# Window attention on six buffers, and a query stage that computes outputs one batch ahead

### Which function is being tuned?

```python
sh_msa, sc_msa, g_msa, sh_mca, sc_mca, g_mca, sh_mlp, sc_mlp, g_mlp = split(silu(mod) @ w_ada + b_ada)
h = _ln(x) * (1 + sc_msa) + sh_msa
h = _self_attn(h, w_qkv, b_qkv, w_so, b_so)        # softmax(q k^T / sqrt(D)) v in windows of 128
x = x + h * g_msa
h = _ln(x) * (1 + sc_mca) + sh_mca
h = _topk_cross_attn(h, context, w_q, b_q, w_kv, b_kv, w_co, b_co)   # TOPK = 16
x = x + h * g_mca
h = _ln(x) * (1 + sc_mlp) + sh_mlp
h = _swiglu(h, w_m1, b_m1, w_m2, b_m2)             # silu(a) * b @ w_m2 + b_m2
x = x + h * g_mlp
```

### What was edited?

- Self-attention has six sets of buffers instead of four. The load of group g + 6 is issued once the last shifted product of group g is done, ahead of the wait for its output. The constant rows of `K` for sets 2 to 5 and the ones of `VO` are now written by GpSimd.
- The bias rows are computed during group 8 instead of before group 0. GpSimd adds them to `xs` within groups 12 to 15 instead of after the last group. The quotient of batch 2 moves from the end of self-attention to the start of the query stage.
- `wso`, `wco`, `wq` and `bq` are loaded once, at the start of self-attention, and `wso` and `wq` lie in the buffer that `wm2` fills later.
- In the query stage output(b + 1) stands ahead of queries(b), on TensorE and VectorE alike; GpSimd takes the normalisation of batch 1 and the quotient of batch 3 ahead of the split of batch 0; the inverses of batch 3 are stored and fetched before the first stores of queries.

The diff, without context that does not matter, the declarations of semaphores, and three counts of `s_wl` that fall from 64 to 48:

```diff
@@ -632,6 +632,11 @@
                for b in range(B)]
+        wm2 = sbuf(top, "wm2", [P, HC, C])
+        wco = sbuf(top, "wco", [P, KC, C])
+        bq = sbuf(top, "bq", [P, KC])
+        wso, wq = wm2[:, 0:KC, :], wm2[:, KC:2 * KC, :]
+        s_wq = sem(top, "s_wq")
         s_den, s_dsum, s_inv, s_rec, s_oU, s_oR, s_divided = (sem(top, n) for n in (
@@ -670,7 +675,9 @@
             LOADS = 7
-            NS = 4
+            NS = 6
+            GB = HEADS // G
+            ROWS_AT = 2 * GB
             Q = [sbuf(s, f"Q{k}", [P, G * L], BF16) for k in range(NS)]
@@ -681,7 +688,7 @@
             gb = sbuf(s, "gb", [P, C])
-            wo = [sbuf(s, f"wo{z}", [P, KC, C]) for z in range(2)]
+            wo = [wso, wco]
             bv = [sbuf(s, f"bv{z}", [P, KC]) for z in range(2)]
@@ -717,26 +724,29 @@
                 def body(g, k, i, left):
-                    b = i - 1
-                    if k == 0 and i:
+                    b = g // GB - 1
+                    if left == NS:
+                        sp.wait_ge(s_b, at(G * (g + 1)))
+                        sp.wait_ge(s_vo, at(g + 1))
+                        sp.sem_inc(s_held, 1)
+                        load(g + NS, k)
+                    if g % GB == 0 and g:
                         for y in range(2):
-                            sp.wait_ge(s_st[y], at(16 * (HEADS // G // 2) * i))
+                            sp.wait_ge(s_st[y], at(16 * (GB // 2) * (b + 1)))
                         sp.wait_ge(s_divided, at(b))
                         sp.sem_inc(s_held, 1)
-                        fetch_denominators(sp, den[:, 0, :], os_d[b * HEADS:i * HEADS, 1, 0, :])
+                        fetch_denominators(sp, den[:, 0, :], os_d[b * HEADS:(b + 1) * HEADS, 1, 0, :])
                         fetch_sums(sp, oU, os_d[:, 0, :, :], b * HEADS, s_oU)
...
                                  ).then_inc(s_st[g % 2], 16)
-                    if left == NS:
-                        load(g + NS, k)
-                    if k == 1 and i:
+                    if g % GB == 1 and g > GB:
                         store_inverses(sp, b)
-                    if k == 2 and i:
+                    if g % GB == 2 and g > GB:
                         fetch_inverses(sp, b)
-                    if i == 2:
-                        load_keys(sp, k, k)
+                    if 2 * GB <= g < 3 * GB:
+                        load_keys(sp, g - 2 * GB, g - 2 * GB)
                 for k in range(NS):
@@ -744,6 +754,8 @@
                     sp.dma_start(bo[z][:, :], row(r)).then_inc(s_wo, 16)
+                sp.dma_start(wq[:, :, :], w_q.rearrange("(k p) n -> p k n", p=P)).then_inc(s_wq, 16)
+                sp.dma_start(bq[:, :], column(b_q), allow_slow_non_contiguous=True).then_inc(s_wq, 16)
                 groups(sp, body)
@@ -753,6 +765,8 @@
                     pool.wait_ge(s_ld[k], at(16 * LOADS * (i + 1)))
+                    if i:
+                        pool.wait_ge(s_pv, at(g - NS + 1))
                     pool.sem_inc(s_held, 1)
@@ -769,27 +783,31 @@
                     front(g, k, i, left)
-                    if i == 1:
-                        nc.gpsimd.memset(VX[k][:, :, HD:2 * HD], 1.0).then_inc(s_minus, 1)
-                        pool.wait_ge(s_minus, at(2 * k + 1))
-                        nc.gpsimd.memset(KX[k][KROWS:P, :], -1.0).then_inc(s_minus, 1)
-                        pool.wait_ge(s_minus, at(2 * k + 2))
-                    if k == 1 and i >= 2:
-                        quotient(i - 2)
-
-                pool.wait_ge(s_set, at(2 * NS))
+                    if g < NS - 2:
+                        pool.wait_ge(s_chain, at(4 * (g + 1)))
+                        nc.gpsimd.memset(K[g + 2][KROWS:P, :], -1.0).then_inc(s_kset, 1)
+                        pool.wait_ge(s_kset, at(g + 1))
+                    if GB <= g < 2 * GB:
+                        n = g - GB
+                        nc.gpsimd.memset(VX[n][:, :, HD:2 * HD], 1.0).then_inc(s_minus, 1)
+                        pool.wait_ge(s_minus, at(2 * n + 1))
+                        nc.gpsimd.memset(KX[n][KROWS:P, :], -1.0).then_inc(s_minus, 1)
+                        pool.wait_ge(s_minus, at(2 * n + 2))
+                    if g % GB == 1 and g >= 2 * GB:
+                        quotient(g // GB - 2)
+                    if g >= 3 * GB:
+                        pool.wait_ge(s_br, at(2))
+                        add_bias(pool, gb, g - 3 * GB, 0)
+
+                for k in range(NS):
+                    nc.gpsimd.memset(VO[k][:, :, HD:2 * HD], 1.0).then_inc(s_vone, 1)
                 groups(pool, body)
-                quotient(B - 2)
                 pool.wait_ge(s_minus, at(2 * SLOTS))
-                pool.wait_ge(s_br, at(2))
-                for b in range(B):
-                    add_bias(pool, gb, b, 0)
             @block.vector
             def _(dve):
-                for k in range(NS):
+                for k in range(2):
                     nc.vector.memset(K[k][KROWS:P, :], -1.0).then_inc(s_set, 1)
-                    nc.vector.memset(VO[k][:, :, HD:2 * HD], 1.0).then_inc(s_set, 1)
                 def maxima_into_q(g, k):
@@ -806,22 +824,24 @@
                         front(g + 2, k % 2)
+                    if g == ROWS_AT:
+                        dve.wait_ge(s_bo, at(1))
+                        for z in range(2):
+                            nc.vector.tensor_copy(bs[z][:, :], psO[0][0:1, z * C:(z + 1) * C]).then_inc(s_bs, 1)
                     if left:
                         maxima_into_q(g + 1, (k + 1) % NS)
-                    if k == 1 and i:
-                        dve.wait_ge(s_den, at(16 * i))
+                    if g == ROWS_AT:
+                        dve.wait_ge(s_bb, at(1))
+                        for z in range(2):
+                            nc.vector.tensor_copy(brow[z][:, :], psO[0][:, z * C:(z + 1) * C]).then_inc(s_br, 1)
+                    if g % GB == 1 and g > GB:
+                        dve.wait_ge(s_den, at(16 * (g // GB)))
                         dve.sem_inc(s_held, 1)
...
                 maxima_into_q(0, 0)
-                dve.wait_ge(s_bo, at(1))
-                for z in range(2):
-                    nc.vector.tensor_copy(bs[z][:, :], psO[0][0:1, z * C:(z + 1) * C]).then_inc(s_bs, 1)
-                dve.wait_ge(s_bb, at(1))
-                for z in range(2):
-                    nc.vector.tensor_copy(brow[z][:, :], psO[1][:, z * C:(z + 1) * C]).then_inc(s_br, 1)
                 groups(dve, body)
@@ -866,6 +886,10 @@
                         pe.wait_ge(s_qb, at(g + 1))
+                        if g < 2:
+                            pe.wait_ge(s_set, at(g + 1))
+                        elif g < NS:
+                            pe.wait_ge(s_kset, at(g - 1))
                     n = g * G + j
@@ -877,6 +901,10 @@
                     pe.wait_ge(s_vo, at(g + 1))
+                    if g == 0:
+                        pe.wait_ge(s_vone, at(NS))
+                    if g == ROWS_AT:
+                        pe.wait_ge(s_br, at(2))
                     if g >= 2:
@@ -897,27 +925,35 @@
                             product(g - 1)
+                        if j == 1 and g == ROWS_AT:
+                            bias_rows()
                     if left:
                         maxima(g + 1, k + 1)
-
-                pe.wait_ge(s_set, at(2 * NS))
+                    if g == ROWS_AT:
+                        spread_rows()
+
+                def bias_rows():
+                    pe.wait_ge(s_wo, at(96))
+                    pe.wait_ge(s_ol, at(ROWS_AT - 1))
+                    for z in range(2):
+                        ps = psO[0][0:1, z * C:(z + 1) * C]
+                        nc.tensor.matmul(ps, ones[0:1, 0:1], bo[z][:, :], start=True, stop=False)
+                        for k in range(KC):
+                            mm = nc.tensor.matmul(ps, bv[z][:, k:k + 1], wo[z][:, k, :], start=False,
+                                                  stop=(k == KC - 1))
+                    mm.then_inc(s_bo, 1)
+
+                def spread_rows():
+                    pe.wait_ge(s_bs, at(2))
+                    for z in range(2):
+                        mm = nc.tensor.matmul(psO[0][:, z * C:(z + 1) * C], ones[0:1, :], bs[z][:, :],
+                                              start=True, stop=True)
+                    mm.then_inc(s_bb, 1)
+
                 for g in range(2):
...
                 maxima(0, 0)
-                pe.wait_ge(s_wo, at(96))
-                for z in range(2):
-                    ps = psO[0][0:1, z * C:(z + 1) * C]
-                    nc.tensor.matmul(ps, ones[0:1, 0:1], bo[z][:, :], start=True, stop=False)
-                    for k in range(KC):
-                        mm = nc.tensor.matmul(ps, bv[z][:, k:k + 1], wo[z][:, k, :], start=False, stop=(k == KC - 1))
-                mm.then_inc(s_bo, 1)
-                pe.wait_ge(s_bs, at(2))
-                for z in range(2):
```

(81 more changed lines are left out.)

### What does the profiler show before the change?

How to read it: one execution, slowest core, us unless ns; L and a number is a source line. 1 busy time by engine, 2 the same in 40 slices (tenths; PEclk the granted TensorE clock), 3 DMA queues, 4 the chain that set the end, 5 groups by cost and what they waited for, 6 DMA issues and landing times. The chain is left out here.

```text
span 1721.0 us, 34504 instructions
## 1 busy us (share of the span) xinstructions
PE 1364.4 (79%) x10454; PEld 752.1 (44%) x10454; DVE 1231.8 (72%) x6065; ACT 1019.9 (59%) x1489; POOL 1028.1 (60%) x986
## 2 busy tenths in 40 slices
PE   5999655452554888888888888888888888879998
PEld 2666334342321444444444444444444444445665
DVE  1677543331465999999999999999999999623332
ACT  1333312221012899999999989999999999721111
POOL 0233212113133888998899898988898989733310
PEclk8999866776675999999999999999999999989999
DMA  5467643562113122222222232222222222022100
GB/s 173 147 199 199 174 106 101 128 147 76 42 49 108 25 54 55 55 56 56 56 59 57 66 97 52 54 57 56 56 56 56 58 50 55 28 104 78 36 13 13
DMA packets 220945, 133.72 MB, mean 78 GB/s; under 512 B 147383, under 2 KB 193085, under 8 KB 220221
## 3 DMA queue, kind: packets, MB, share of 16 engines
q1 hardware_dynamic: 220734, 131.31, 28.6%
HBM read 79.75 MB, written 51.52 MB: 76 GB/s over the span
## 5 line engine op out<-in xcount | busy, mean ns | idle before, releaser
L1120 DVE MAX8 cand<-S 128x8 f32<-128x101 f32 (+1 forms) x4096 | 763.6, 250 | 18.9 <-ACT S L1230 9.2
L1248 ACT ACTIVATE W<-psB 128x512 f32<-128x512 f32 (+1 forms) x832 | 468.7, 641 | 72.1 <-PE psB L1321 70.5
L1079 POOL TENSOR_SCALAR N<-S,next 128x1601 bf16<-128x1601 f32 x256 | 411.4, 1607 | 41.1 <-DVE next L1141 21.4
L1083 POOL TENSOR_SCALAR N<-N 128x1601 bf16<-128x1601 bf16 x256 | 390.4, 1525 | 49.2 <-POOL N L1079 36.0
L1230 ACT COPY S<-psS 128x1601 f32<-128x1601 f32 x256 | 390.2, 1524 | 38.5 <-PE psS L1296 27.6
L1318 PE MATMUL psB<-Q,KX 99*128 99x512 bf16 (+1 forms) x832 | 320.9, 386 | 30.6 <-POOL N L1083 24.4
L1321 PE MATMUL psB<-negbig,N 128*128 128x128 bf16 (+1 forms) x3328 | 323.4, 219 | 0.0
L1296 PE MATMUL psS<-KX,Q 96*128 96x512 bf16 (+1 forms) x1024 | 222.8, 341 | 110.8 <-ACT S L1230 96.9
L1321 PEld LDWEIGHTS psB<-negbig,N 128*128 128x128 bf16 (+1 forms) x3328 | 260.0, 99 | 100.0 <-issue 1.9
L1334 PE MATMUL psO<-W,VX 128*32 128x512 f32 x1536 | 205.4, 607 | 0.7 <-ACT W L1248 0.7
L1296 PEld LDWEIGHTS psS<-KX,Q 96*128 96x128 bf16 x1024 | 84.9, 99 | 201.0 <-ACT S L1230 119.8
(11 more groups left out here) (127 smaller groups left out, 1808.4 us busy)
## 6 DMA issues: line engine op xcount, KB each, us to landing
oc_d<-OL SPq DMA_DIRECT2D x64, 256.0 KB, 6.2
KX<-kc_d SPq DMA_DIRECT2D x64, 150.1 KB
kc_d<-Pt SPq DMA_DIRECT2D x72, 128.0 KB
vc_d<-vhc SPq DMA_DIRECT2D x4, 1664.0 KB, 6.9
VX<-vc_d SPq DMA_DIRECT2D x64, 104.0 KB
KX<-kc_d SPq DMA_DIRECT2D x64, 100.1 KB
cs<-in_ctx_dram SPq DMA_DIRECT2D x4, 1536.0 KB
odd<-oc_d SPq DMA_DIRECT2D x22, 256.0 KB
```

Source lines behind the costliest of these rows:

```text
L1079: nc.gpsimd.tensor_scalar(N[r][w][:, 0:LC], S[r][w][:, 0:LC], -1.0, next8[r][:, w, 7:8], ALU.mult, ALU.add).then_inc(s_half, 1)
L1083: nc.gpsimd.tensor_scalar(N[r][w][:, 0:LC], N[r][w][:, 0:LC], FAR, 0.0, ALU.min, ALU.max).then_inc(s_pick, 1)
L1120: run = nc.vector.max(cand[:, w, 8 * c:8 * c + 8], S[r][w][:, c * RUN:min(LC, (c + 1) * RUN)])
L1248: nc.scalar.activation(W[0:rows[kt], slot(k, kt), :], psB[bank(k, j)][0:rows[kt], :], ACT.Exp).then_inc(s_e, 1)
```

### How long did it take before?

| what | before |
|---|---|
| median of 3 runs | 1723.94 us (1722.25 to 1732.78) |
| profiled execution | 1722.82 us, span 1721.0 us |
| TensorE busy in the span | 1364.4 us, 79% |
| VectorE busy | 1231.8 us, 72% |
| ScalarE busy | 1019.9 us, 59% |
| GpSimd busy | 1028.1 us, 60% |
| load of the first group of self-attention issued | at 210.4 us |
| store of its output issued, and of the last group's | at 252.0 us, at 407.3 us |
| first transfer of the query stage issued | at 428.1 us |
| first transfer of cross-attention issued | at 532.5 us |

### Faster or slower?

Faster: a run takes 7.0% less time than it did.

The changed kernel takes 1604.2 us (median of 4 runs, 1602.35 to 1610.64) against 1723.6 us for the kernel before it on the same chip. The ratio is 0.9303, with a 95% interval of 0.9262 to 0.9345: 7.0% faster, about 119 us.

The account below looks back on a forecast made before the run. Between the first loads of self-attention and cross-attention no engine is full and the order of waits sets the end. Savings of 48, 6, 20 and 21 us, 95 in all, less 10: 1724 - 85 = 1639 us, range 1608 to 1675.

Parts of the forecast that it names:

- Six buffers would hide the load: Self-attention: six buffers and the earlier load give a transfer over two groups of time, removing TensorE's waits; 48 us off.
- Not computing the bias rows before group 0 frees some 6 us more: Start of self-attention: leaving out the bias rows ahead of group 0 saves some 6 us.
- 20 us at the stage's end: End of self-attention: TensorE's 26.5 us idle behind GpSimd's bias additions and the weights shrinks to about 6 us; 20 us off.
- 21 us in the query stage: Query stage: output one batch ahead overlaps the query product and splits, 7 us off each of three batches.
- 10 us given back for additions beside VectorE, the bias rows and batch 3's inverses: Deduction of 10 us: additions slowing VectorE in groups 12 to 15, bias rows in group 8, batch 3's inverses before first split.
- the strongest counter-case: Both stages: GpSimd's longer queue becomes the chain, denser traffic delays loads as before; about 1745 us; slower by over 1%: 0.02.
- the sum: Whole kernel: savings of 95 us less 10 us given back, 1724 - 85 = 1639 us.
- The ring: Self-attention's group loop over its sets of buffers: removing 12 waits for values, 52.5 us in all, takes 48 us off.

### Why was the prediction right about the direction and too small?

**The main cause.** The change removed TensorE's wait for the next group's load, 52.5 us in 12 waits, and by that also gave TensorE its full clock. With four sets of buffers and late loads put back into the changed kernel, it took 1670.6 us instead of 1604.2 us, the waits were back with 49.8 us, and the granted clock of the stage fell from 0.90 to 0.72. So 66 of the 119 us hang on the ring. Another 26 us come from the order of the query stage (1629.9 us with the old order), and by the trace 19 us from the end of self-attention and 14 us from its start. Together these are 6 us more than was gained, since parts of the change act on one another: in a ring that waits for its loads the bias rows in group 8 cost more.

**Six buffers would hide the load: right.** No wait for the values is left within the ring. The estimate of the transfers, 1.2 MB of a group in under 5 us because the DMA engines moved 127 GB/s at half their time, held too: they moved 251 GB/s from 235 to 258 us, and TensorE did not wait for them there. Whether more would go through, no run shows.

**"Not computing the bias rows before group 0 frees some 6 us more": right in kind, too small.** It freed 14.2 us, from 31.3 to 17.1 us between the first load and the first shifted product. The wait for the weights in the kernel before was 5.5 us, but behind it stood the chain of the rows themselves, TensorE to VectorE and back twice, another 9.3 us, which I left out. With the rows back in front, the changed kernel started its first group 20.8 us later and took 1622.8 us.

**20 us at the stage's end: right in size, its cause only in part.** From the last shifted product to the query stage's first matmul it was 29.3 us and is 10.1 us, 19.2 us less. I named GpSimd's additions and the weights. The additions did take 13.1 us there (413.4 to 426.5), but they stood so late because the quotient of batch 2 in front of them waited 13.9 us for its inverses, until 411.1 us. With that quotient kept in the next stage and all four additions moved back behind the last group, they ended before the last store, and only 4.7 us passed from that store to the next stage's first transfer. The weights, in the kernel before, arrived 4.9 us after the stage's first transfer; no run took their early load back alone.

**21 us in the query stage: right.** Computing the output one batch ahead was to save 7 us on each of three batches. It was 24.9 us; with the old order put back the stage took 99.5 us again, instead of 74.5 us. A part of at most 5 us is clock, because TensorE was busy for 50.0 us with the old order and for 45.2 us with the new one: the first three query products took 3.6 us each instead of 5.3 to 6.7 us, with a granted clock of 0.78 instead of 0.69 in the stage.

**10 us given back for additions beside VectorE, the bias rows and batch 3's inverses: 13.4 us, and mostly for something else.** GpSimd's additions did not slow VectorE's row maxima (two took 1.29 us beside an addition and elsewhere alike), and batch 3's quotient ran without a wait for its inverses. The bias rows in group 8 cost 3.5 us, a group of 8.9 us against 5.4 us. What I had not seen is the quotient of batch 1. In the kernel before, GpSimd already stood idle for 8.5 us until its inverses were there, but TensorE was waiting for a load in that time and lost nothing:

```profile
378.30 0.60 PE L856 MATMUL psS<-K,Q 96*128 96x128 bf16 x4 [4.56 <-DMA V<-vs_d]
...
381.78 2.34 POOL L768 TENSOR_TENSOR wm<-oU,oR 128x1024 f32<-128x1024 f32 x1 [8.47 <-issue]
```

Now GpSimd stands idle for 11.4 us from 302.3 us on, and no load holds TensorE. The quotient (2.3 us), an addition (3.1 us) and the split of the maxima of group 14 stand behind that wait in its queue, so that TensorE idles for 9.9 us. The timeline of the kernel after:

```profile
307.74 1.68 SPq L445 DMA_DIRECT2D oR<-rec_d  x2
...
313.73 2.34 POOL L782 TENSOR_TENSOR wm<-oU,oR 128x1024 f32<-128x1024 f32 x1 [11.42 <-issue]
...
320.69 1.87 PE L883 MATMUL psT<-identb,mp 128*3 128x128 bf16 x16 [9.88 <-POOL mp L672]
```

This is read from the trace; no run took that wait away. It is the part of the strongest counter-case, a longer GpSimd queue ahead of the maxima, that came true, once instead of in each group.

**The range.** Its lower end of 1608 us allowed for 31 us more than the sum. The ring (20 us), the stage's start (8 us) and the query stage (4 us) came out that much better, 32 us in all, which is already more than that. The kernel took 35 us less than the sum, and fell outside.

### What carries over to other kernels?

Where an engine waits in each turn of a loop, ask not only how long it waits but at which clock it works behind the wait: read the duration of the same matmul before and after, and price the turn at the fast one. Compare the depth of a ring of buffers with the place of its loads by the number of turns that one round of load and use spans. Here four sets of buffers with the load behind the output's store spanned one turn (1670.6 us), four sets with the load behind the last read two (1618.6 us), and six sets with the late load three (1609.1 us), so either remedy alone brought most of it. And when a loop gets twice as fast, look for side chains whose waits used to lie under another wait, such as the inverses here.

### What did the runs show of the hardware?

- TensorE's granted clock depends on being busy, and useless work raises it: with 16 extra matmuls per group the clock went from 0.70 to 0.97 and the kernel became 0.95% faster.
- Some of SyncE's own issues took longer in the kernel after than in the one before. Three transfers into `K` took 1.36 us to issue in the ring before and up to 4.45 us after; one store took 3.25 us instead of 0.34 us:

```profile
293.27 4.45 SPq L720 DMA_DIRECT2D K<-ks_d  x3
...
304.38 3.25 SPq L742 DMA_DIRECT2D os_d<-OL  x1
```

- The mean load of the DMA engines does not explain it: their share was 0.56 from 293 to 298 us and 0.51 from 304 to 308 us, as in the ring before (0.52), while from 252 to 258 us, at a share of 1.07, three transfers into `K` took 1.28 and 2.30 us. The cause stays open.
- The fetch of the inverses, which stands behind these in the same queue, was issued only at 307.7 us. Whether it is this delay or the place of the fetch in the queue that makes GpSimd wait stays open too.
- VectorE's normalisation in the query stage is slower beside GpSimd's work on whole batches. Four of its instructions took 1.38 us with GpSimd idle and 5.90 us beside the quotient of batch 3 and an addition; beside an addition alone they took 3.87 us (from 395.27 us), and 3.88 us in the kernel before (from 464.26 us). The kernel after:

```profile
352.42 1.38 DVE L301 TENSOR_SCALAR xn<-xs,mv,rs 128x256 f32<-128x256 f32 x4 [1.59 <-POOL rs L310]
...
363.35 5.90 DVE L301 TENSOR_SCALAR xn<-xs,mv,rs 128x256 f32<-128x256 f32 x4 [1.61 <-POOL rs L310]
```

- TensorE's idle time can be spent without delaying a load: with the extra matmuls a load was still used 6.4 us after its first issue (302.65 to 309.07), against 6.2 us without them.
